# Issuing the load of the query and key weights from ACT's queue instead of SyncE's

### Which function is being tuned?

```python
Q = (q @ W_q.T).reshape(B, T_q, N_HEADS, D_K).transpose(0, 2, 1, 3)
K = (k @ W_k.T).reshape(B, T_k, N_HEADS, D_K).transpose(0, 2, 1, 3)
V = (v @ W_v.T).reshape(B, T_k, N_HEADS, D_K).transpose(0, 2, 1, 3)
Q = apply_rope(Q, cos_q, sin_q)
K = apply_rope(K, cos_k, sin_k)
scores = jnp.einsum('bhqd,bhkd->bhqk', Q, K) / scale
attn = jax.nn.softmax(scores, axis=-1)
...
x = x + _L0_xattn_ref(_layernorm(x, axis=-1), ctx_1024, ctx_1024, L0_xattn_W_q, L0_xattn_W_k, L0_xattn_W_v, L0_xattn_W_o)
x = x + _L0_ffn_ref(_layernorm(x, axis=-1), L0_ffn_norm_w, L0_ffn_wq, L0_ffn_keys, L0_ffn_expert_down, L0_ffn_expert_up)
x = x + _L1_xattn_ref(_layernorm(x, axis=-1), ctx_1024, L1_xattn_Wq, L1_xattn_bq, L1_xattn_Wk, L1_xattn_bk, L1_xattn_Wv, L1_xattn_bv, L1_xattn_Wo, L1_xattn_bo)
x = x + _L1_ffn_ref(_layernorm(x, axis=-1), L1_ffn_rhs)
```

### What was edited?

One line moves from SyncE's program to ACT's. There it stands behind the issue of the first tile of the context and ahead of ACT's first wait and its first load of a function table. The destination, the bytes and the semaphore stay the same.

```diff
         @block.sync
         def _(sp):
             sp.dma_start(a_x[:, 0, :], x[:, 0, :]).then_inc(S["x_first"], 16)
-            sp.dma_start(wt[:, WQ0:WQ0S, :], w_qk[:, WQ0:WQ0S, :]).then_inc(S["w_qk_in"], 16)
             sp.dma_start(const[:, C_COS + P:C_SIN + P], table[:, C_COS + P:C_SIN + P]).then_inc(S["table_in"], 16)
             sp.dma_start(a_x[:, 1:, :], x[:, 1:, :]).then_inc(S["x_rest"], 16)
             sp.dma_start(ctx_t[:, 1:, :], ctx[:, 1:, :]).then_inc(S["ctx_rest"], 16)
...
         @block.scalar
         def _(act):
             act.dma_start(ctx_t[:, 0, :], ctx[:, 0, :]).then_inc(S["ctx_first"], 16)
+            act.dma_start(wt[:, WQ0:WQ0S, :], w_qk[:, WQ0:WQ0S, :]).then_inc(S["w_qk_in"], 16)
```

### What did one profiled run look like?

One profiled execution on the slowest core, in us unless ns is written; L12 is line 12 of the kernel. 1 busy time (PEld: TensorE's weight loads), 2 busy tenths in 40 slices (PEclk: granted clock), 3 DMA queues, 4 the chain that ended last, 5 costly groups with the idle time before them and its releaser, 6 DMA issues.

```text
span 123.5 us, 3826 instructions; the slowest of 8 cores (122.2 to 123.5 us)
## 1 busy us (share of the span) xinstructions
PE 112.5 (91%) x1397; PEld 92.3 (75%) x1397; DVE 108.2 (88%) x455; ACT 85.4 (69%) x123; POOL 89.2 (72%) x115
## 2 busy tenths in 40 slices
PE   6977999979995999999999999999999999996781
PEld 6934856647861599988999897979988898764570
DVE  6269749887998999999999999999999999689991
ACT  4211184137899999999999999999999981134220
POOL 5659365517999999999999999899999921130310
PEclk9999999999999999999999999999999999999999
DMA  4799800000000000000000000000000000000002
GB/s 89 138 332 329 278 8 0 8 3 5 0 0 5 0 11 0 0 0 0 5 0 3 0 5 0 0 0 5 3 0 0 5 0 0 5 0 5 3 0 85
DMA packets 2322, 4.11 MB, mean 33 GB/s; under 512 B 384, under 2 KB 1792, under 8 KB 2176
## 3 DMA queue, kind: packets, MB, share of 16 engines
q1 hardware_dynamic: 2160, 3.80, 10.7%
q10 hardware_dynamic: 144, 0.07, 0.2%
HBM read 3.61 MB, written 0.26 MB: 31 GB/s over the span
## 4 chain that ended last, share of the span: by engine, by line
PE 36%; DVE 26%; POOL 25%; issue 8%; ACT 3%; DVEq 0%; POOLq 0%
POOL b_w L1159 16%; PE banks L504 12%; PE banks L526 4%; DVE b_crest L1481 3%; DVE b_wd L1512 3%; DVE rows L1376 2%; ACT a_pt L864 2%; DVE b_ctop L1487 2%; PE banks L447 2%; POOL rstd L1131 2%; DVE stats L1348 2%; PE banks L555 2%; PE banks L584 1%; DVE c_rec L1560 1%; POOL b_cand L1182 1%
## 5 line engine op out<-in xcount | busy, mean ns | idle before, releaser
L1159 POOL TENSOR_TENSOR b_w<-b_sim 128x1024 f32<-128x1024 f32 x30 | 56.5, 1916 | 3.6 <-ACT b_sim L791 3.6
L895 ACT ACTIVATE b_w<-b_w,b_nthr 128x1024 f32<-128x1024 f32 x32 | 35.2, 1144 | 0.3 <-DVE b_nthr L1495 0.2
L504 PE MATMUL banks<-const,b_wd 128*128 128x128 f32 x256 | 30.8, 274 | 0.1
L504 PEld LDWEIGHTS banks<-const,b_wd 128*128 128x128 f32 x256 | 28.1, 141 | 1.9 <-issue 1.0
L1512 DVE TENSOR_SCALAR b_wd<-b_w,b_nthr,b_thr 128x1056 f32<-128x1056 f32 (+1 forms) x18 | 22.5, 1252 | 0.2
L1131 POOL TENSOR_TENSOR rstd<-mean_var,neghalf 128x1 f32<-128x1 f32 x13 | 8.1, 628 | 18.2 <-DVE mean_var L1351 18.2
L901 ACT ACTIVATE b_wd<-b_w,b_thr 128x1024 f32<-128x1024 f32 x14 | 15.8, 1144 | 0.0
L1417 DVE TENSOR_REDUCE a_nm<-banks 128x8 f32<-128x1024 f32 x8 | 9.6, 1216 | 2.0 <-PE banks L419 1.8
L322 PE MATMUL banks<-ones 128*128 128x128 f32 x56 | 10.1, 323 | 1.1 <-POOL ones L1043 1.1
L322 PEld LDWEIGHTS banks<-ones 128*128 128x128 f32 x56 | 8.9, 233 | 1.4 <-POOL ones L1043 1.1
L864 ACT ACTIVATE a_pt<-banks 128x1024 f32<-128x1024 f32 x8 | 7.9, 1019 | 1.9 <-PE banks L447 1.9
(11 more groups left out here) (189 smaller groups left out, 236.6 us busy)
## 6 DMA issues: line engine op xcount, KB each, us to landing
b_wd<-router_dram SPq DMA_DIRECT2D x1, 1280.0 KB, 8.4
down_t<-down_dram SPq DMA_DIRECT2D x1, 512.0 KB, 9.1
up_sb<-up_dram SPq DMA_DIRECT2D x1, 512.0 KB, 10.3
wt<-w_last_dram SPq DMA_DIRECT2D x1, 320.0 KB, 9.2
out_dram<-a_x SPq DMA_DIRECT2D x4, 64.0 KB, 1.7
a_x<-x_dram SPq DMA_DIRECT2D x1, 192.0 KB, 4.7
ctx_t<-ctx_dram SPq DMA_DIRECT2D x1, 192.0 KB, 4.9
wt<-w_qk_dram SPq DMA_DIRECT2D x1, 128.0 KB, 2.2
```

Source lines behind the costliest of these rows:

```text
L504: last = pe.matmul(at(EXPERTS_AT[t] + c // 4, P, c % 4 * P), slot(t, h)[:, c * P:(c + 1) * P], ident, start=(h == 0 and c % 4 == 0), stop= ...
L895: act.activation(sums_of(t, h), sums_of(t, h), ACT.Prelu, bias=b_nthr[:, t, h:h + 1], alpha=STEEP)\
L1159: pool.tensor_tensor(sums_of(t, h), b_sim[:, t, 2 * h, :].unsqueeze(2).to_broadcast([P, NKEY, NKEY]), b_sim[:, t, 2 * h + 1, :].unsqueeze( ...
```

### What were the times without the change?

| what | value |
|---|---|
| median of 3 runs (lowest to highest) | 125.83 us (125.33 to 126.67) |
| the profiled execution's own time | 125.22 us |
| its span, slowest core, 4 (next slowest, core 1; least) | 123.5 us (123.3; 122.2) |
| PE busy | 112.5 us, 91% |
| DVE busy | 108.2 us, 88% |
| Pool busy | 89.2 us, 72% |
| ACT busy | 85.4 us, 69% |
| core 4, ACT: issue of the context's first tile | 0.80 to 1.21 us |
| core 4, ACT: first function-table load, and the activation behind it | 1.24 to 2.52, and to 2.73 us |
| loaded from memory | 3.61 MB, nearly all in the first fifth |
| TensorE's granted clock, by core | 0.997 to 1.000 of 2.4 GHz |

### Faster or slower?

New time over old: 1.0103, so slower.

The kernel became slower. The changed kernel took 127.63 us (126.98 to 128.21) against 125.83 us; the ratio is 1.0103, 95% interval 1.0054 to 1.0151. On another chip, where it was run again, it was 127.07 against 125.64 us, ratio 1.0144 (1.0077 to 1.0211). The forecast was 125.5 us, at most 126.3. In all that follows the ratios leave out executions in which a die was disturbed and the medians don't, so the ratio counts where the two differ; it is not the quotient of two medians.

What follows compares the result with a forecast made beforehand. The first 8 us were taken as bound by arrivals and a chain behind them. Half of core 4's gain of at most 0.47 us gave 125.83 - 0.25 = 125.6, rounded down to 125.5 us; range 124.8 to 126.3.

Steps and rivals of the forecast that it cites:

- the weights' issue would stay where it was: Start of the kernel: ACT is free to issue the weights at about 1.21 us, against 1.22 on SyncE.
- ACT's later function-table load would cost nothing: Before ACT's swap: the load moves from 1.24 to about 1.67, ending about 3.16; the swap began only at 3.47.
- SyncE's other loads would be issued 0.47 us earlier: SyncE's queue: table, other tiles of x and rest of context each issued about 0.47 us earlier.
- the size of the delay by sharing: Cores getting weights later: table competes, delaying them as much as it comes forward; strongest adverse case 0.4 us, time 126.2 us.
- the slowest core would improve by half of its own gain: Core 4, longest by 0.2 us: gains at most 0.47 us; half, 0.25, counted as other cores take its place.

### Why was the prediction wrong?

The forecast was 125.5 us with 126.3 at most; the measured times were 127.6 and, on a second chip, 127.1 us, 1.0 and 1.4% slower than before. The main cause: the weights of the queries and keys, now issued at 1.23 us on ACT's queue at the same moment as the rotation table on SyncE's, landed 1.3 to 2.1 us later than when SyncE issued them 0.47 us ahead of the table. ACT copies them with neighbouring columns swapped before TensorE can project keys and queries; it started this swap at 6.14 and 5.26 us in the mean of the cores of two profiles, against 4.06 and 3.96 before. TensorE waited longer at a low clock, and its first scores came at 11.4 and 10.0 us instead of 9.0 and 9.2. The change cost nothing behind them.

1. That the weights' issue would stay where it was, and that ACT's later function-table load would cost nothing, was right. The issue was at 1.23 us, and the function-table load ended at 3.00, before any weights landed.

2. That SyncE's other loads would be issued 0.47 us earlier was right as to the issue and did not reliably pay in landing. The table landed at 5.9 and 4.9 us in the mean of two profiles, against 5.4 and 5.6 before. It did not matter either: DVE's rotation of the first keys, which had waited for the table on four and on seven of the eight cores in two profiles of the kernel before, now waited on all eight cores of both profiles for the keys' projection, which needs the weights.

3. The step that failed is the size of the delay by sharing: a table sent earlier on another queue would delay the weights "as much as it comes forward", at most 0.4 us. The mean was 1.3 to 2.1 us, and the worst core lost 4.1 us (core 1, swap at 7.67 instead of 3.55). Two things were lost at once, and neither is small.

   The first is the head start of 0.47 us over the table and SyncE's other loads. With a 2.5 KB load in the weights' old place, so that the table was issued at 1.70 us again, the weights still on ACT's queue, the swap started at 4.67 us, and the median was 125.91 us: the head start is worth 0.6 to 1.5 us of landing there, not 0.47.

   The second is the place on SyncE's queue. With the table on ACT's queue and the weights on SyncE's, issued level, the swap started at 4.54 us, 0.7 to 1.6 us earlier than with the weights on ACT's; and of two such loads the one on ACT's queue landed last on every core. That kernel was still 0.8% slower than the one before (ratio 1.0082, from 1.0042).

   ACT's queue is not slow by itself, nor does the function-table load disturb it: with all SyncE's further loads held back until the weights had landed, the swap started at 3.87 us in the mean. As we read it, a load that is alone for 0.47 us gets its packets in first, and one that starts level shares with what is issued beside it to the end, the transfer engines being full (a share of 0.9 to 1.1 in all stretches from 6 to 14 us on core 1). Each of these figures is from one profile, and two profiles of the changed kernel differ by 0.9 us. No run held back the table alone, so the rest of x and of the context, which also leave 0.47 us earlier, may have their part.

   The Trainium skill says in Trainium Kernel Development and Optimization, section Key Constraints: transfers issued from several engines run on the same 16 DMA engines and interleave, and issuing from several at once only saves the issuing engine's time. The Trainium skill's page DMA: Bandwidth & Descriptors, section Queues, rings and completion order, adds that each of these engines takes a packet of one queue and then of another in turn. The traces agree: the two loads of 128 KB that were issued together in the changed kernel landed 0.2 to 0.5 us apart on every core, where the weights had been 0.4 to 2.8 us ahead of the table in the first profile of before.

4. The clock was not in the sum at all, a term put at nothing. While the weights were late, TensorE stood idle, and the 128x384 products of the keys behind them took up to 1.49 us instead of 0.88, on seven cores of the first profile and four of the second. On core 1 the clock had risen and fell behind the wait: it was granted 0.50, that is 1.2 GHz, from 9 to 12 us. On six of the seven it had not risen yet. By the pace of its products (0.21 us from one 128x128 product to the next, 0.11 later), TensorE starts every execution at its lower clock. In the kernel before every core was at the higher one by 4.2 to 7.0 us, these six only by 9.4 to 13.6 us, after the wait.

   Where the clock had risen in time the loss was smaller: on core 4, with the swap at 5.61 us, the first scores came at 9.83, and on cores 0 and 6, with the swap at 5.55 and 5.68, at 11.08 and 11.20. In the second profile, with the swap at 4.96 on three cores, they came at 9.07 and 9.20 with the clock up and at 10.25 without. So the clock alone is worth 1.0 to 1.4 us on a core that misses the rise.

   The first scores started 0.9 to 1.1 us later in the mean when the clock alone was disturbed (the kernel before without 12 of the 16 products that only keep TensorE busy ahead of its projections, weights on time): 126.61 us, 0.5% more. With eight more such products in the changed kernel, so that TensorE worked while it waited, all 128x384 products were back at 0.81 to 0.88 us, with weights as late as 6.71 us.

   The Trainium skill's page TensorE: Matmul & The Clock Gate, Part 1, says that the array has a full and a half rate and that recent activity decides between them. The trace agrees: on core 1 TensorE was idle from 6 to 8 us, and its clock was 0.50 behind it.

5. That the slowest core would improve by half of its own gain, since others take its place, looked at the wrong end. The time is that of the worst of eight cores, and what grew most is the worst case: the swap, between 3.4 and 5.3 us before, started at up to 7.67 and 6.60 us after. The mean span of the cores rose by 0.8 to 1.1 us, from 123.0 to 123.8 and 124.1, and the medians by 1.4 to 1.8 us.

What stays open is the split of the measured 1.4 to 1.8 us into direct lateness and clock. The cores above price a missed rise of the clock; on how many cores it is missed differs between executions: seven and four had slow products in two profiles. Nor is it settled how much of the loss is left by the second queue once the head start is given back (ratio 1.0066, interval from 1.0019), or how much the late weights would cost on one queue: with the table issued ahead of the weights on SyncE's queue, the ratio was 1.0026 (0.9976 to 1.0076).

### What carries over to other kernels?

When the transfer engines are about to be full, the load that gates the first work should be issued first, ahead of its competitors; to move it to another engine's queue frees an issue slot, but the slot goes to a competitor. Take the price of the head start from landing times, not from issue times (0.47 us of issue were 0.6 to 1.5 us of landing here), and look at the core on which the gating load is already the latest. Holding the other loads back until it has landed goes too far: that made the kernel 1.8% slower. Ahead of a wait that may grow, ask what TensorE will do meanwhile: idle time there can be paid a second time, in slower products. At the start of a kernel, read the clock from the length of like products, not from the granted clock alone.

### What did the runs show of the hardware that had not been expected?

- The same load of 128 KB, issued at 1.2 us on every core, landed between 3.4 and 5.1 us on different cores of one execution and between 3.3 and 5.3 us in another; issued on ACT's queue, level with another load of its size on SyncE's, between 4.5 and 7.6 us in two.
- When two loads of 128 KB were issued together on SyncE's and on ACT's queue, the one on ACT's queue landed last on all cores of three profiles, by 0.2 to 1.5 us, whichever load it was; and on all cores of a fourth, the changed kernel with more products to keep TensorE busy, by 0.1 to 0.9 us.
- The granted clock in the profile reads 1.00 before a core's first rise, while the products run at the lower pace. On core 5 of the changed kernel it says 1.00 from the start to 13 us, and the first 128x384 products took 1.49 us there, the same as on core 1 at 0.50; in the opening of all profiles products of 128x128 follow each other every 0.21 us, and every 0.11 us after the rise.
- The moment of that rise differs between cores of one execution, between 4.2 and 7.0 us in the kernel before with the same work on all.
- A core's mean granted clock of 0.986 need not come from the start: on core 0 of the changed kernel it was 0.50 from 42 to 44 us. Such a dip stood near 40 us in one core of the kernel before too, and these two cores are about 1 us longer behind the first scores than most others.
